# Transposing the incidence matrix H by DMA instead of by TensorE

### What is the reference?

```python
# layer 0, per graph; H = (adj != 0), w = first row of adj
H  = (adj != 0)
Dn = 1 / (H @ w)                  # per node
Be = 1 / H.sum(axis=0)            # per hyperedge (column of H)
conv(x, W, b) = Dn * (H @ (Be * (H.T @ (x @ W.T)))) + b
h  = layer_norm(relu(conv(x, W1, b1))) * gamma + beta      # 512 wide
x1 = layernorm(x + conv(h, W2, b2) + x)
# layer 1; A = max(H, identity), dinv = rsqrt(rowsum(A))
out = layernorm(x1 + tanh(dinv * A @ (dinv * x1) @ W + b))
```

### What was edited?

The four transposes on TensorE go, and with them their place in PSUM bank 1, their semaphore, and the wait of U for the copy of H's transpose. SyncE issues two transposing DMAs per graph instead, from `Hb` to a new SBUF tile `HTb`, and ScalarE's copy with row sums reads `HTb`. In `load_x` SyncE now waits for the H of the graph before, ahead of the second small load, which the transposes for that graph then follow.

```diff
--- before.py
+++ after.py
@@ -108,6 +88,7 @@
         x_t = sb("x_t", [P, 4, CT, D])
         wd_t = sb("wd_t", [P, 4, 2, CT])
         Hb = sb("Hb", [P, 2, CT, C], BF16)
+        HTb = sb("HTb", [P, 2, CT, C], BF16)
         HT = sb("HT", [P, 4, CT, C], F32R)
         cnt = sb("cnt", [P, 2, CT])
         cnt1 = sb("cnt1", [P, 2, CT])
@@ -153,15 +134,15 @@
         ps = ctx.enter_context(nc.psum_tensor("ps", [P, 8, 512], F32))
         R_BANK, V_BANK = (0, 1), (0, 7)
         S_BANK, U_BANK, Z_BANK = (2, 3), 1, 6
-        Y_BANK, A_BANK, W_BANK, HT_BANK = 5, 4, 7, 1
+        Y_BANK, A_BANK, W_BANK = 5, 4, 7
         G_BANK, B_BANK = (4, 5), 6
-        psHT = ps[:, HT_BANK, 0:C].bitcast(BF16)
 
 
         s_w1, s_w2, s_wb = sem("w1_in"), sem("w2_gamma_beta_in"), sem("w_and_biases_in")
         s_adj = [sem(f"adj_in{j}") for j in range(4)]
         s_x = [sem(f"x_in{j}") for j in range(4)]
         s_wd = [sem(f"wd_in{j}") for j in range(4)]
+        s_ht = [sem(f"ht_transposed{j}") for j in range(2)]
         s_out = [sem(f"out_stored{j}") for j in range(2)]
         s_id0, s_id = sem("ident_zeroed"), sem("consts_made")
         w1_ps, w1_hi, w1_lo = sem("w1t_in_psum"), sem("w1_hi"), sem("w1_lo")
@@ -169,8 +150,8 @@
         g_ps, b_ps, gg_hi, gg_lo, bw_in = sem("gt_in_psum"), sem("bw_in_psum"), sem("g_hi"), sem("g_lo"), sem("bw_ready")
         ww_hi, ww_lo = sem("w_weights_hi"), sem("w_weights_lo")
 
-        p_ht, p_s, p_u, p_r0, p_r1 = (
-            sem(n) for n in ("ht_in_psum", "s_in_psum", "u_in_psum", "r_in_psum0", "r_in_psum1"))
+        p_s, p_u, p_r0, p_r1 = (
+            sem(n) for n in ("s_in_psum", "u_in_psum", "r_in_psum0", "r_in_psum1"))
         p_v0, p_v1, p_w, p_y, p_z = (
             sem(n) for n in ("vt_in_psum0", "vt_in_psum1", "hw_in_psum", "y_in_psum", "z_in_psum"))
         p_a = sem("agg_in_psum")
@@ -212,6 +193,8 @@
             def load_x(g, j):
                 sp.dma_start(wd_t[:, j, 0], adj[g, 0].rearrange("(t p) -> p t", p=P),
                              allow_slow_non_contiguous=True).then_inc(s_wd[j], 16)
+                if live(g, -1):
+                    sp.wait_ge(v_h, g)
                 sp.dma_start(wd_t[:, j, 1], diag_of(g), allow_slow_non_contiguous=True).then_inc(s_wd[j], 16)
                 sp.dma_start(x_t[:, j], x[g].rearrange("(t p) c -> p t c", p=P)).then_inc(s_x[j], 16)
 
@@ -249,6 +232,12 @@
                     if live(g, -4):
                         sp.wait_ge(v_xb, g - 3)
                     load_x(g, j)
+                if live(t, 3):
+                    g, j2 = t + 3, (k + 1) % 2
+                    if not live(t, 4):
+                        sp.wait_ge(v_h, g + 1)
+                    for c in range(CT):
+                        sp.dma_start_transpose(HTb[:, j2, :, c * P:(c + 1) * P], Hb[:, j2, c]).then_inc(s_ht[j2], 16)
                 if live(t, -4):
                     g, j2 = t - 4, k % 2
                     sp.wait_ge(a_o, g + 1)
@@ -395,9 +384,9 @@
                     nc.scalar.activation(v[:, j2, 0], z[:, j2, 0], ACT.Relu).then_inc(a_relu0, 1)
                 if live(t, 3):
                     g, j, j2 = t + 3, (k + 3) % 4, (k + 1) % 2
-                    act.wait_ge(p_ht, g + 1)
+                    act.wait_ge(s_ht[j2], (g - j2) * 16 + 32)
                     for e in range(CT):
-                        last = nc.scalar.activation(HT[:, j, e], psHT[:, e * C:(e + 1) * C], ACT.Copy,
+                        last = nc.scalar.activation(HT[:, j, e], HTb[:, j2, e], ACT.Copy,
                                                     accum_out=cnt[:, j2, e:e + 1])
                     last.then_inc(a_ht, 1)
                 if live(t, 1):
@@ -707,20 +696,6 @@
                                              lambda q: hwhi[:, j2, q], lambda q: hwlo[:, j2, q]), CT)
                     last.then_inc(p_y, 1)
                 once(t, -1, wait_constants)
-                if live(t, 1):
-                    g, j2 = t + 1, (k + 1) % 2
-                    pe.wait_ge(v_h, g + 1)
-                    if live(g, -2):
-                        pe.wait_ge(v_z1, g - 1)
-                    elif live(g, -2):
-                        pe.wait_ge(v_u, g - 1)
-                    elif live(g, -1):
-                        pe.wait_ge(a_ht, g)
-                    for e in range(CT):
-                        for c in range(CT):
-                            last = nc.tensor.transpose(psHT[:, e * C + c * P:e * C + (c + 1) * P],
-                                                       Hb[:, j2, c, e * P:(e + 1) * P], ident_bf[:])
-                    last.then_inc(p_ht, 1)
                 if live(t, -1):
                     g, j2 = t - 1, (k + 1) % 2
                     pe.wait_ge(a_relu0, g + 1)
@@ -750,12 +725,8 @@
                     g, j, j2 = t, k, k % 2
                     pe.wait_ge(g_x, g + 1)
                     pe.wait_ge(v_s, g + 1)
-                    if live(g, 1):
-                        pe.wait_ge(a_ht, g + 2)
-                    elif live(g, -1):
+                    if live(g, -1):
                         pe.wait_ge(v_z1, g)
-                    elif live(g, -1):
-                        pe.wait_ge(v_u, g)
                     for d in range(DT):
                         cs = slice(d * P, (d + 1) * P)
                         last = product(ps[:, U_BANK, d * C:(d + 1) * C],
```

### What did one profiled run look like?

How to read it: one execution, slowest core, us unless ns; L and a number is a source line. 1 busy time by engine, 2 the same in 40 slices (tenths; PEclk the granted TensorE clock), 3 DMA queues, 4 the chain that set the end, 5 groups by cost and what they waited for, 6 DMA issues and landing times.

```text
span 457.3 us, 9843 instructions
## 1 busy us (share of the span) xinstructions
PE 425.9 (93%) x3220; PEld 404.8 (89%) x3220; DVE 415.6 (91%) x1072; ACT 327.1 (72%) x709; POOL 380.6 (83%) x719
## 2 busy tenths in 40 slices
PE   2689999999999999999999999999999999999742
PEld 2678999999999999999999999999999999999741
DVE  1878999999999999999999999999999999999741
ACT  3456667777787777777787778777787778776542
POOL 4547789999989899999989899999989999986533
PEclk9899999999999999999999999999999999999965
DMA  7711111222221122222221122222221121000002
GB/s 219 206 44 32 29 40 47 70 70 70 72 69 38 33 69 69 69 69 69 69 51 41 47 69 69 69 69 69 69 48 36 57 70 47 26 23 25 23 24 69
DMA packets 45465, 28.04 MB, mean 61 GB/s; under 512 B 19072, under 2 KB 44800, under 8 KB 45440
## 3 DMA queue, kind: packets, MB, share of 16 engines
q1 hardware_dynamic: 45440, 27.73, 21.8%
HBM read 19.33 MB, written 8.39 MB: 61 GB/s over the span
## 4 chain that ended last, share of the span: by engine, by line
PE 90%; DVE 4%; DMA 2%; SPq 1%; POOL 1%; ACT 1%; issue 1%; ACTq 0%; POOLq 0%
PE ps L637 82%; PE ps L729 3%; PE ps L736 3%; DMA x<-in_L_gnn_beta_dram 2%; PE ps L721 1%; DVE y L497 1%; DVE bn_y L512 0%; DVE vlo L526 0%; DVE xdlo L594 0%; PE ps L662 0%; POOL rs_o L335 0%; DVE th L453 0%; POOL res L328 0%; DVE out_t L453 0%; DVE Hb L548 0%
## 5 line engine op out<-in xcount | busy, mean ns | idle before, releaser
L320 POOL TENSOR_TENSOR hwlo<-hw,hwhi 128x512 fp32r<-128x512 f32 x32 | 45.3, 1417 | 10.9 <-ACT hwhi L374 10.9
L328 POOL TENSOR_TENSOR res<-x,th 128x512 f32<-128x512 f32 x32 | 41.5, 1298 | 8.4 <-ACT th L382 8.4
L440 ACT ACTIVATE x<-y,nb_y,rs_y 128x256 f32<-128x256 f32 x64 | 35.0, 594 | 18.0 <-POOL nb_y L298 17.9
L594 DVE SCALAR_TENSOR_TENSOR xdlo<-x,sc,xdhi 128x256 fp32r<-128x256 f32 x64 | 44.0, 728 | 2.0 <-ACT xdhi L369 2.0
L324 POOL TENSOR_TENSOR xlo<-x_t,xhi 128x512 fp32r<-128x512 f32 x32 | 44.1, 1379 | 0.0
L386 ACT ACTIVATE v<-z 128x512 f32<-128x512 f32 x32 | 20.3, 633 | 31.0 <-DVE z L602 31.0
L637 PE MATMUL ps<-Ghi,vhi 128*128 128x256 f32 x256 | 40.7, 281 | 1.4 <-DVE vlo L526 1.3
L637 PE MATMUL ps<-W1hi,uhi 128*128 128x512 f32 x128 | 40.2, 395 | 0.9 <-DVE ulo L566 0.9
L637 PE MATMUL ps<-Ghi,vlo 128*128 128x256 f32 x256 | 40.8, 282 | 0.0
L637 PE MATMUL ps<-Glo,vhi 128*128 128x256 f32 x256 | 40.8, 282 | 0.0
L637 PE MATMUL ps<-W1lo,uhi 128*128 128x512 f32 x128 | 40.3, 397 | 0.0
(11 more groups left out here) (120 smaller groups left out, 1577.6 us busy)
## 6 DMA issues: line engine op xcount, KB each, us to landing
adj_t<-in_adj_dram SPq DMA_DIRECT2D x32, 256.0 KB, 3.6
x_t<-in_x_dram SPq DMA_DIRECT2D x32, 256.0 KB, 3.0
out_dram<-out_t SPq DMA_DIRECT2D x32, 256.0 KB, 3.0
wd_t<-in_adj_dram SPq DMA_DIRECT2D x64, 1.0 KB, 2.0
z<-in_L_gnn_W_dram SPq DMA_DIRECT2D x2, 512.0 KB, 5.7
b_b<-in_L_gnn_b_dram SPq DMA_DIRECT2D x2, 256.0 KB, 5.3
x<-in_L_gnn_gamma_dram SPq DMA_DIRECT2D x1, 256.0 KB, 5.9
x<-in_L_gnn_beta_dram SPq DMA_DIRECT2D x1, 256.0 KB, 6.9
```

The lines of the kernel that those rows point to most:

```text
L320: nc.gpsimd.tensor_tensor(hwlo[:, j2], hw[:, j2], hwhi[:, j2].bitcast(F32), ALU.subtract).then_inc(g_w, 1)
L328: nc.gpsimd.tensor_tensor(res[:, j2], x1[:, j], th[:, j2], ALU.add).then_inc(g_res, 1)
L440: last = nc.scalar.activation(x1[:, j, c], y[:, j2, c], ACT.Identity, bias=nb_y[:, j2, c:c + 1], scale=rs_y[:, j2, c:c + 1])
L594: last = nc.vector.scalar_tensor_tensor(xdlo[:, j2, c], x1[:, j, c], sc[:, j, 2 + c:3 + c], xdhi[:, j2, c].bitcast(F32), ALU.mult, ALU.sub ...
```

### What were the times without the change?

| | before |
|---|---|
| time, median of 3 runs | 458.72 us (455.09 to 459.6) |
| profiled execution, span | 457.3 us (a time of its own is not on the page) |
| TensorE matmul busy | 425.9 us, 93% |
| TensorE weight load busy | 404.8 us, 89% |
| VectorE busy | 415.6 us, 91% |
| ScalarE busy | 327.1 us, 72% |
| GpSimd busy | 380.6 us, 83% |
| DMA queue 1, share of 16 engines | 21.8% |
| chain that ended last | 90% TensorE, 4% VectorE, 2% DMA |

### What was expected?

The prediction took TensorE to bound the kernel past the start, with VectorE also full. Its terms were 458.7 - 3.7 + 3 = 458 us; it named 457.5 us, range 449 to 477 us.

### What happened to the run time?

About level: a run takes 0.34% less time than it did.

| | before | after |
|---|---|---|
| time, median of 20 runs each | 457.5 us (455.09 to 459.6) | 455.65 us (454.62 to 457.64) |
| ratio after to before | | 0.9966, 95% interval 0.995 to 0.9981 |
| span of the profiled execution | 457.3 us | 453.5 us (its own time 455.31 us) |
| TensorE matmul busy | 425.9 us | 416.4 us |
| VectorE busy | 415.6 us | 406.7 us |

The account below looks back on a forecast made before the run.

Parts of the forecast that it names:

- Both terms: Over the whole kernel: 3.7 us gained by taking the transposes off TensorE, 3 us lost at the start.
- The gain per graph: Steady part, TensorE: removing four transposes frees 0.23 us per graph, at most 7.4 us, of which 3.7 us was counted.
- half: Steady part: only 3.7 us of the 7.4 us bound counted, since VectorE has no idle time and its work stays.
- The steady DMAs: Steady part, SyncE's queue: transposing DMAs have about 8 us, less roughly 1.5 us for earlier issues; no engine waits.
- The slow case: Steady part: transposing DMAs overrun 6.5 us, TensorE waits 0.5 us a graph, about 471 us; slower by over 1%: 0.34.
- The start: Kernel start: first H goes through a queue filled with initial loads, delaying loads behind it; 3 us more, unhidden.

### Why was the prediction right, and where its terms were wrong?

- **The outcome.** Forecast was 457.5 us, likeliest within 1%, where the kernel before took 458.7; measured was 455.65 us where the longer series of before took 457.5, ratio 0.9966. The prediction's terms add up to 458.0 us, 0.7 us under its figure for before; why it then named 457.5 it does not say. The main cause of so small a result is that two effects of opposite sign offset each other in large part: each graph takes 12.69 us instead of 12.92, which is 6.4 us from the first transposes of v to the last, and the start is 3.8 us late. Both terms were too small, the gain by 2.7 us and the loss by 0.8, and these errors partly offset each other too: that the total came so near was in part luck. With the first two graphs' H transposed by TensorE and the rest by DMA, the start came back to 26.49 us from 30.11 and the kernel took 451.74 us, ratio 0.9864.
- **The gain per graph: size off.** The prediction took 7.4 us as the bound, 0.23 us for each of 32 graphs, and counted half, 3.7 us, since VectorE filled its window too. Measured was 6.4 us. With the four transposes put back on TensorE, unread, the period went from 12.69 to 12.92 us, so between these two periods TensorE's order set the time and VectorE did not.
- **Why half was wrong.** The prediction read one window of one graph, in which VectorE was busy for 13.10 of 13.10 us. It held a pair of `xdlo` operations of 1.96 us; the same pair takes 0.87 us in about every other graph of the kernel before. Two graphs of the kernel before, VectorE (DVE) and GpSimd (POOL):

```profile
200.25 1.96 DVE L594 SCALAR_TENSOR_TENSOR xdlo<-x,sc,xdhi 128x256 fp32r<-128x256 f32 x2
200.63 1.30 POOL L320 TENSOR_TENSOR hwlo<-hw,hwhi 128x512 fp32r<-128x512 f32 x1 [0.24 <-ACT hwhi L374]
...
213.19 0.87 DVE L594 SCALAR_TENSOR_TENSOR xdlo<-x,sc,xdhi 128x256 fp32r<-128x256 f32 x2
213.67 1.56 POOL L320 TENSOR_TENSOR hwlo<-hw,hwhi 128x512 fp32r<-128x512 f32 x1
```

  The two engines' operations overlap in both graphs. Where `hwlo` starts 0.38 us behind the pair, it takes 1.30 us and the pair is drawn out; where it starts 0.48 us behind, the pair stays short and `hwlo` takes 1.56 us. After the change five of the 27 graphs between 53 and 396 us have the long pair, and the shorter period had its room there. With the transposes put back on TensorE the pair was short in all of these graphs and the period 12.92 us, so the long pair had not set it. Being busy throughout was, in part, waiting for GpSimd. The Trainium skill, page "SBUF — State Buffer", section "Who interferes with whom", says that these two engines share one pair of SBUF ports under an exclusive lock; the trace agrees in that the long pair ends 0.28 us after `hwlo` does, and in that in each graph between 53 and 396 us before the change one of the two is drawn out and the other is not.
- **VectorE was not far away all the same.** With one more operation of 0.33 us per graph the period rose from 12.69 to 12.96 us, since another operation, `xb`, then met GpSimd and grew from 0.75 to 1.39 us, or the additional one did. VectorE's share of the chain that ended last rose from 3% to 41%. That a VectorE this full would limit a gain was sound as a worry; for the 0.23 us in question it did not hold.
- **The steady DMAs: right.** The prediction expected them to land within the 8 us that they had. They land 2.7 us after the start of their issue (2.9 us for the 256 KB load of x), no engine waits for them between 100 and 350 us, and without any transposition the period was 12.68 us. The slow case, a wait of 0.5 us in each graph, did not come about. Its 471 us were also added up wrong: 458 + 16 is 474 us, and 471 leaves out the loss at the start that the text says is in it. The Trainium skill, page "Advanced Engine Details and Errata", section "X-Bar Transpose (TRN2)", calls such DMAs as fast as regular ones. The runs bear this out only in part. The landing takes about as long as a load's, 2.7 us against 2.9, but for 64 KB against 256 KB. The 4.2 MB of the transposes add 4 to 6 points to the DMA queue's share of the engines, where 27.7 MB of loads and stores take 21.8 to 22.8: by these figures 1.2 to 1.9 times as much per byte, an estimate. The issue takes 1.23 us of SyncE against 0.4 to 0.5 us for a load.
- **The start: mechanism right, 3 us against 3.8.** H of the first graph is ready at 4.0 us in both kernels. Its copy by ScalarE started at 4.77 us with TensorE and at 8.68 us with the DMAs: 0.95 us behind two load issues, 2.56 us for the two issues of its own, 1.2 us until the second has landed. The 3.9 us reach the first product of S (14.71 us instead of 10.82), and the products with gamma start 2.9 us late, at 16.13 us. This is the way that the prediction had in mind, and its 3 us fit it. What it missed is the second graph's H: its transposes are issued at 11.76 us behind eight loads and land at 17.60 us, and the chain of waits runs through them. They make the transposes of v 3.8 us late (30.11 us instead of 26.31) where the first H would have made them 2.9, an estimate. Nor was it foreseen how tight the rest of that queue is: the weights issued ahead of the first transposes made it 33.30 us, and the second graph's transposes issued ahead of the weights 30.71 us.
- **Left open.** By the traces the change is worth 2.6 us, once the clock at the end is taken out; by the medians 1.85 us. Single runs of a kernel differ by 3 to 4.5 us. In part this goes with the mean granted clock: after the change the three runs at 0.983 took 454.9 to 455.1 us and the one at 0.968 took 457.6, but runs at 0.976 took anything from 455.1 to 457.2. Where the rest goes wasn't settled.

### What carries over to other kernels?

An engine that is shown busy throughout need not be the limit. Compare its operations with themselves in other graphs: if the same one takes 0.87 and 1.96 us, the difference can be room, though it may be taken again by the next shift in time. Price a move from an engine to a DMA at the start apart from the steady part: in the steady part a latency of 2.7 us disappeared, at the start it was added nearly whole, with the issue time of every DMA before it in the queue. Look there at every graph that fills the pipeline, since here the second one's H, not the first one's, ended last. Where a loop has a peeled start, the first graphs may take another way than the rest; here that alone turned 0.3% into 1.4%.

### What did the runs show of the hardware?

- A transposing DMA of 128x256 bf16 from SBUF to SBUF holds SyncE for 1.23 us in the median, a load of 256 KB 0.4 to 0.5 us. All 64 of them move 4.2 MB (32.23 - 28.04) in 18,400 packets (63,896 - 45,465). The queue's share of the DMA engines was 21.8% and 22.8% in the two kernels without them, and 26.9 to 27.9% in those with all 64.
- The transposed H lands 2.7 us after the start of its issue in the median, and 5.6 us at worst, at the start of the kernel.
- A VectorE operation that overlaps one of GpSimd can be drawn out while it is shown busy: the `xdlo` pair took 0.87 or 1.96 us, `xb` 0.67 or 1.47 us. Where the pair was short, GpSimd's `hwlo` took 1.56 us instead of 1.30.
- The same 98 matmuls at the end stood in 32.8 or 34.0 us, by how much of that stretch was at a granted clock of 0.5; a difference of spans of this size says nothing about the change.
